# Expert tiles of 256 rows with gate and up computed transposed, and the tile table by products

### What does this kernel compute?

```python
router_probs = jax.nn.softmax(x_flat @ gate_w, axis=-1)
top_k_probs, top_k_idx = jax.lax.top_k(router_probs, TOP_K)          # TOP_K = 2 of E = 8
top_k_probs = top_k_probs / jnp.sum(top_k_probs, axis=-1, keepdims=True)
gate_up = jnp.einsum('nd,edh->enh', x_flat, gate_up_w)               # d = 256, h = 2 * 512
hidden = jax.nn.silu(gate_up[..., :F]) * gate_up[..., F:]
expert_out = jnp.einsum('enf,efd->end', hidden, down_w)              # f = 512, d = 256
output = sum of the two chosen experts' rows, weighted by top_k_probs
```

### What was edited?

A tile is now 256 rows; 64 such tiles are followed by 8 of 128 rows, one for each expert's odd block at most. Each partition holds two list entries, so a wide tile has two gathers and two scatters, and its scatters wait for those of the tile before, not for each other. Gate and up are computed transposed: a 128x128 block of weights is stationary and x streams 256 columns, so the hidden tile comes out with f on partitions, in four blocks, and its transposes are gone. Silu, the product and the split work on one block of 128 x 256 at a time. The down products of a tile follow in the same tile, behind the transpose of x for the next one. The table is made by broadcast products and reductions in place of a loop over experts.

```diff
     tokens = images * SEQ
     cap = -(-tokens // 128) * 128
-    tiles = (2 * tokens + E * 127) // 128
-    tiles = -(-tiles // Tile.UNROLL) * Tile.UNROLL
-    return tokens, cap, tiles, (E - 1) * cap + tiles * 128
+    most = (2 * tokens + E * 127) // 128
+    big = -(-(most - E) // 2)
+    big = -(-big // Tile.UNROLL) * Tile.UNROLL
+    return tokens, cap, big, big + E, E * cap + 256 * big
...
             ch(v.tensor_tensor(ncnt[:, :], run[0:1, :], c0, ALU.subtract))
             ch(v.tensor_scalar(ntile[:, :], ncnt[:, :], 1.0 / 128, 127.0 / 256, ALU.mult, ALU.add))
             ch(v.tensor_scalar(ntile[:, :], ntile[:, :], MAGIC, -MAGIC, ALU.add, ALU.add))
-            ch(v.tensor_copy(tend[:, :], ntile[:, :]))
-            for e in range(1, E):
-                ch(v.tensor_tensor(tend[:, e:e + 1], tend[:, e - 1:e], ntile[:, e:e + 1], ALU.add))
-
-            ch(v.tensor_tensor(toff[:, :], tend[:, :], ntile[:, :], ALU.subtract))
-            ch(v.scalar_tensor_tensor(toff[:, :], toff[:, :], -128.0, c0, ALU.mult, ALU.add))
-            ch(v.tensor_tensor(tstep[:, 1:E], toff[:, 1:E], toff[:, 0:E - 1], ALU.subtract))
-            idx = cst[0:1, C_BASE + E:C_BASE + E + tiles]
-            ch(v.tensor_scalar(trow[:, :], idx, 128.0, toff[:, 0:1], ALU.mult, ALU.add))
-            ch(v.tensor_scalar(texp[:, :], idx, 0.0, None, ALU.mult))
-            for e in range(1, E):
-                ch(v.tensor_scalar(tge[:, :], idx, tend[:, e - 1:e], None, ALU.is_ge))
-                ch(v.tensor_tensor(texp[:, :], texp[:, :], tge[:, :], ALU.add))
-                ch(v.scalar_tensor_tensor(trow[:, :], tge[:, :], tstep[:, e:e + 1], trow[:, :], ALU.mult, ALU.add))
+            ch(v.tensor_scalar(took[:, 0, :], ntile[:, :], 0.5, -0.25, ALU.mult, ALU.add))
+            ch(v.tensor_scalar(took[:, 0, :], took[:, 0, :], MAGIC, -MAGIC, ALU.add, ALU.add))
+            for k, sel, n, size in groups:
+                ch(v.tensor_tensor(tsum[:, :, :], upper, bcast(took[:, k, :], 1, E), ALU.mult))
+                ch(v.tensor_reduce(out=tend[:, k, 1:E + 1], in_=tsum[:, :, :], axis=AX.X, op=ALU.add))
+                if k == 0:
+                    ch(v.tensor_scalar(tend[:, 0, :], tend[:, 0, :], float(big), None, ALU.min))
+                    ch(v.tensor_tensor(took[:, 0, :], tend[:, 0, 1:E + 1], tend[:, 0, 0:E], ALU.subtract))
+                    ch(v.scalar_tensor_tensor(took[:, 1, :], took[:, 0, :], -2.0, ntile[:, :], ALU.mult, ALU.add))
+                    ch(v.scalar_tensor_tensor(toff[:, 0, 0:E], tend[:, 0, 0:E], -256.0, c0, ALU.mult, ALU.add))
+                else:
+                    ch(v.scalar_tensor_tensor(toff[:, 1, 0:E], took[:, 0, :], 256.0, c0, ALU.mult, ALU.add))
+                    ch(v.scalar_tensor_tensor(toff[:, 1, 0:E], tend[:, 1, 0:E], -128.0, toff[:, 1, 0:E], ALU.mult, ALU.add))
+                ch(v.tensor_scalar(toff[:, k, E:E + 1], tend[:, k, E:E + 1], -size, float(E * cap), ALU.mult, ALU.add))
+                ch(v.tensor_tensor(tstep[:, k, :], toff[:, k, 1:E + 1], toff[:, k, 0:E], ALU.subtract))
+                ch(v.tensor_tensor(tge[:, sel, :], bcast(idx[:, sel], 2, E), bcast(tend[:, k, 1:E + 1], 1, n), ALU.is_ge))
+                ch(v.tensor_scalar(trow[:, sel], idx[:, sel], size, toff[:, k, 0:1], ALU.mult, ALU.add))
+            ch(v.tensor_reduce(out=texp[:, :], in_=tge[:, :, 0:E - 1], axis=AX.X, op=ALU.add))
+            for k, sel, n, size in groups:
+                ch(v.tensor_tensor(tge[:, sel, :], tge[:, sel, :], bcast(tstep[:, k, :], 1, n), ALU.mult))
+            ch(v.tensor_reduce(out=tpart[:, :], in_=tge[:, :, :], axis=AX.X, op=ALU.add))
+            ch(v.tensor_tensor(trow[:, :], trow[:, :], tpart[:, :], ALU.add))
...
-            nc.gpsimd.indirect_dma_start(out=xg[:, i.place(ROWS), :], out_offset=None, in_=x2_dram, in_offset=rows(i)) \
-                .then_inc(x_in[i.place(ROWS)], 16)
+            for b in range(wide(i)):
+                nc.gpsimd.indirect_dma_start(out=xg[:, i.place(ROWS), b, :], out_offset=None, in_=x2_dram, in_offset=rows(i, b)) \
+                    .then_inc(x_in[i.place(ROWS)], 16)
 
         def body(i, n):
             if has(i.next(AHEAD), n):
                 fetch(i.next(AHEAD))
-            upto(pool, act_y, i.v + 1)
-            upto(pool, added, i.v * 16)
-            pool.sem_inc(held, 1)
-            nc.gpsimd.indirect_dma_start(out=out, out_offset=rows(i), in_=y_sb[:, i.place(2), :], in_offset=None,
-                                         bounds_check=tokens - 1, oob_is_err=False, compute_op=ALU.add) \
-                .then_inc(added, 16)
+            upto(pool, added, blocks(i) * 16)
+            for b in range(wide(i)):
+                upto(pool, act_y, blocks(i) + b + 1)
+                pool.sem_inc(held, 1)
+                nc.gpsimd.indirect_dma_start(out=out, out_offset=rows(i, b), in_=y_sb[:, i.place(2), b, :], in_offset=None,
+                                             bounds_check=tokens - 1, oob_is_err=False, compute_op=ALU.add) \
+                    .then_inc(added, 16)
...
         def transpose_x(i):
-            upto(pe, x_in[i.place(ROWS)], i.laps(ROWS) * 16)
+            upto(pe, x_in[i.place(ROWS)], fetched(i))
             upto(pe, act_xh, i.v)
             upto(pe, dve_xl, i.v)
             for c in range(DC):
-                last = nc.tensor.transpose(xt_b[:, blk(c)], xg[:, i.place(ROWS), blk(c)], ident[:, :])
+                for b in range(wide(i)):
+                    at = 256 * c + 128 * b
+                    last = nc.tensor.transpose(xt_b[:, at:at + 128], xg[:, i.place(ROWS), b, blk(c)], ident[:, :])
             last.then_inc(pe_xt, 1)
 
-        def down(i):
-            e = pe.value_load(tile_expert[0:1, bass.ds(i.v, 1)], min_val=0, max_val=E - 1)
-            upto(pe, act_hh, i.v + 1)
-            upto(pe, dve_hl, i.v + 1)
-            upto(pe, act_y, i.v)
-            n = 0
-            for c in range(FC):
-                for a, w in ((hh, dn[0]), (hh, dn[1]), (hl, dn[0])):
-                    n += 1
-                    last = mm(y_b[:, 0:D], a[:, i.place(2), c, :], w[:, bass.ds(e, 1), c, :],
-                              start=(n == 1), stop=(n == 3 * FC))
-            last.then_inc(pe_y, 1)
-
-        def body(i, n):
-            e = pe.value_load(tile_expert[0:1, bass.ds(i.v, 1)], min_val=0, max_val=E - 1)
-            k = i.place(2)
+        def gate_up(i, e):
             upto(pe, act_xh, i.v + 1)
             upto(pe, dve_xl, i.v + 1)
-            upto(pe, dve_hid, i.v - 1)
-            for bank, lo, done in ((gate_b, 0, pe_g), (up_b, F, pe_u)):
-                m = 0
-                for c in range(DC):
-                    for a, w in ((xh, gu[0]), (xh, gu[1]), (xl, gu[0])):
-                        m += 1
-                        last = mm(bank[k][:, :], a[:, k, c, :], w[:, bass.ds(e, 1), c, lo:lo + F],
-                                  start=(m == 1), stop=(m == 3 * DC))
-                last.then_inc(done, 1)
+            k, n = i.place(2), 128 * wide(i)
+            for f in range(FC):
+                for bank, first, free, done in ((gate_b[f % 2], 0, act_silu, pe_g), (up_b[f % 2], F, dve_hid, pe_u)):
+                    upto(pe, free, i.v * FC + f - 1)
+                    lo = first + f * 128
+                    m = 0
+                    for c in range(DC):
+                        for a, w in ((xh, gu[0]), (xl, gu[0]), (xh, gu[1])):
+                            m += 1
+                            last = mm(bank[:, 0:n], w[:, bass.ds(e, 1), c, lo:lo + 128], a[:, k, c, 0:n],
+                                      start=(m == 1), stop=(m == 3 * DC))
+                    last.then_inc(done, 1)
+
+        def down(i, e):
+            upto(pe, act_y, blocks(i))
+            for c in range(FC):
+                upto(pe, act_hh, i.v * FC + c + 1)
+                upto(pe, dve_hl, i.v * FC + c + 1)
+                for b in range(wide(i)):
+                    for m, (a, w) in enumerate(((hh, dn[0]), (hh, dn[1]), (hl, dn[0]))):
+                        last = mm(y_b[b][:, 0:D], a[:, c, blk(b)], w[:, bass.ds(e, 1), c, :],
+                                  start=(c == 0 and m == 0), stop=(c == FC - 1 and m == 2))
+                    if c == FC - 1:
+                        last.then_inc(pe_y, 1)
+
+        def body(i, n):
+            e = expert.pop("next") if "next" in expert else expert_of(i)
+            gate_up(i, e)
             if has(i.next(1), n):
                 transpose_x(i.next(1))
-            if has(i.next(-1), n):
-                down(i.next(-1))
-            upto(pe, dve_hid, i.v + 1)
-            upto(pe, act_hh, i.v)
-            upto(pe, dve_hl, i.v)
-            for c in range(FC):
-                last = nc.tensor.transpose(ht_b[:, blk(c)], hid[:, blk(c)], ident[:, :])
-            last.then_inc(pe_ht, 1)
+                if (i.k + 1) % Tile.UNROLL:
+                    expert["next"] = expert_of(i.next(1))
+            down(i, e)
 
...
+        def silu(i, f):
```

(173 more changed lines are left out.)

### What did one profiled run look like?

One profiled execution on the slowest core, in us unless ns is written; L12 is line 12 of the kernel. 1 busy time (PEld: TensorE's weight loads), 2 busy tenths in 40 slices (PEclk: granted clock), 3 DMA queues, 4 the chain that ended last, 5 costly groups with the idle time before them and its releaser, 6 DMA issues. The chain is left out here.

```text
span 2406.0 us, 46759 instructions
## 1 busy us (share of the span) xinstructions
PE 2069.0 (86%) x11964; PEld 1061.3 (44%) x12049; DVE 1573.6 (65%) x4036; ACT 1211.6 (50%) x2360; POOL 910.8 (38%) x894
## 2 busy tenths in 40 slices
PE   4789999899898898998999989871099999999997
PEld 2333444443343443443344433321066666666665
DVE  4477898887887887887888898841633333333332
ACT  1256566566555665665656666650444444434443
POOL 2222242332323423333333234133245555555554
PEclk9899999999999999999999998985599999999999
DMA  2322322322222322223222232201533333333332
GB/s 90 91 67 58 89 87 70 93 72 84 74 80 68 84 72 83 83 70 88 67 81 81 66 85 73 66 27 57 180 48 55 56 53 55 54 54 55 52 55 36
DMA packets 181072, 171.87 MB, mean 71 GB/s; under 512 B 40002, under 2 KB 169620, under 8 KB 180884
## 3 DMA queue, kind: packets, MB, share of 16 engines
q1 hardware_dynamic: 150612, 134.81, 19.4%
q0 software_dynamic: 30272, 34.80, 9.1%
HBM read 100.70 MB, written 68.93 MB: 71 GB/s over the span
## 5 line engine op out<-in xcount | busy, mean ns | idle before, releaser
L1148 DVE TENSOR_REDUCE mxs<-bank 128x1 f32<-128x512 f32 x1024 | 697.0, 684 | 199.9 <-PE bank L494 186.3
L824 ACT ACTIVATE pt<-bank 128x512 f32<-128x512 f32 x1024 | 589.0, 593 | 385.9 <-PE bank L503 383.5
L494 PE MATMUL bank<-ks,qs 96*128 96x512 bf16 x1024 | 401.5, 393 | 89.9 <-DVE mxs L1148 70.4
L503 PE MATMUL bank<-qs,ks 99*128 99x512 bf16 x1024 | 397.3, 389 | 8.9 <-ACT pt L824 8.4
L1698 POOL DMA_INDIRECT out<-y_sb,ids x136 | 214.6, 1578 | 272.6 <-DMA out<-y_sb,ids 194.9
L512 PE MATMUL bank<-pt,v_sb 128*32 128x512 f32 x2048 | 280.8, 621 | 0.0
L494 PEld LDWEIGHTS bank<-ks,qs 96*128 96x128 bf16 x1024 | 103.5, 101 | 359.7 <-DVE mxs L1148 247.4
L975 POOL DMA_INDIRECT list_dram<-pay,slot_i x130 | 138.3, 1064 | 253.2 <-DVE pay L1273 218.7
L1823 DVE TENSOR_TENSOR hid_e<-bank,act_g 128x512 f32<-128x512 f32 x136 | 94.1, 692 | 210.2 <-PE bank L1744 210.2
L1827 DVE TENSOR_TENSOR hl<-bank,hh 128x512 bf16<-128x512 f32 x136 | 94.1, 692 | 210.2 <-ACT hh L1797 210.2
L1744 PE MATMUL bank<-gu_l,xh 128*128 x544 | 206.7, 380 | 23.0 <-issue 21.5
(11 more groups left out here) (283 smaller groups left out, 3519.0 us busy)
## 6 DMA issues: line engine op xcount, KB each, us to landing
qs<-qk_dram SPq DMA_DIRECT2D x128, 128.0 KB, 2.5
ks<-qk_dram SPq DMA_DIRECT2D x64, 192.0 KB, 3.2
xt<-x_t SPq DMA_DIRECT2D x16, 512.0 KB, 4.1
h_dram<-h_sb SPq DMA_DIRECT2D x16, 512.0 KB, 3.8
qs<-qk_dram SPq DMA_DIRECT2D x128, 64.0 KB, 2.2
ks<-qk_dram SPq DMA_DIRECT2D x64, 128.0 KB, 3.2
hw<-h_dram SPq DMA_DIRECT2D x16, 512.0 KB, 4.5
out<-hw SPq DMA_DIRECT2D x16, 512.0 KB, 3.0
```

The costliest lines, as they stand in the source:

```text
L494: mm(score[u % 2][:, :], qs[0:QK, h, blk(t)], ks[0:QK, h, :], start=True, stop=True) \
L503: mm(scoret[u % 2][:, :], ks[0:QK + MROWS, h, blk(t)], qs[0:QK + MROWS, h, :], start=True, stop=True).then_inc(s("pe_st"), 1)
L824: f(pt[:, t % 2, j, :], scoret[u % 2][:, :], ACT.Exp).then_inc(s("act_exp"), 1)
L1148: v.reduce_max(mxs[:, t, g * GH + j:g * GH + j + 1], score[u % 2][:, :], AX.X).then_inc(s("dve_mx"), 1)
```

### What were the times without the change?

| what | before |
|---|---|
| median of 3 runs | 2406.64 us |
| the profiled execution, its own time | 2407.87 us |
| its span in the profile | 2406.0 us |
| TensorE busy over the span | 2069.0 us (86%) |
| first gate product of the expert part starts | 1741.46 us |
| table work on VectorE, between two weight splits on the chain | 1709.48 to 1720.15 us |
| silu, 128x512 | 597 ns |
| x high part from PSUM on ScalarE, 128x256 | 383 ns |
| product of gate and up on VectorE, 128x512 | 692 ns |
| scaled result to SBUF on ScalarE, 128x256 | 473 ns |

### Faster or slower?

Change in run time: -3.0%.

The changed kernel takes 2333.74 us (median of 4 runs, 2332.09 to 2338.3), against 2405.58 us before; the ratio is 0.9702, with a 95% interval of 0.9684 to 0.972.

What follows compares the result with a forecast made beforehand. The prediction took TensorE to bound the 136 expert tiles. From 2406.6 us it took 65 for hidden transposes, added 6 for narrow tiles and took 3 for the table, rounded to 2344 us, range 2316 to 2376.

Steps and rivals of the forecast that it cites:

- TensorE bounds them: In the 136 expert tiles from 1741 us on, TensorE was said to set the time, busy 241.31 of 250 us.
- Only the hidden transposes really go: In the 64 wide tiles, gate and up cost the same and the hidden tile's transposes vanish: 65 us gained.
- The forecast's own sum: For a wide tile: 8.29 us of TensorE work plus 0.19 us of issue, 8.48 us against 9.50 for two old tiles.
- carried over as issue: In each tile, about 0.19 us of the 4.75 us period beyond TensorE's 4.56 us, kept once per wide tile.
- The rival, scatters that do not overlap: On GpSimd, a wide tile's two scatters run in series: 9.8 us a tile, ending near 2415 us; chance of slower 0.06.
- the landing: In GpSimd's scatters, landing takes about 3.2 us past an issue of 1.58 us; two in flight need 6.4 us.
- The narrow tiles: The eight 128-row tiles at the end serialise silu, product and split: 5.5 us each, 6 us lost.
- The table: Ahead of the expert tiles, the table's 10.7 us on the chain gets fewer but wider operations: 3 us gained.

### Why was the prediction right, and in what it was wrong?

The forecast was 2344 us with a range of 2316 to 2376; 2333.74 was measured. The direction and the size hold, the size in part by luck: the forecast took TensorE's stream for the only limit of a tile, and the change happened to lift two others of nearly the same length along with it.

**The main cause.** Before the change three limits lay within about 0.2 us of each other in a tile of 128 rows: TensorE's stream of 4.56 us; the wait in TensorE's queue (hidden tile, its transposes, the read of the next expert's number from memory, next gate product), 4.67 us around and about 0.5 us more once in a lap of eight tiles; and the chain of scatters, about 3.8 us to the landing and 0.9 us of issue, 4.7 to 4.8 us. The change relieves all three: no hidden transposes to stream or to wait for, the number read once for 256 rows and ahead of the down products, and two scatters in flight. What remains is TensorE's stream, 8.30 us for 256 rows in the chain and 8.36 us on average against 2 x 4.77.

What shows it: in the kernel before, leaving out three of four hidden transposes alone gave a ratio of 0.9989 (0.9968 to 1.001) to that kernel's own time, reading the number ahead of the down products alone 0.999 (0.9974 to 1.0007), and two chains of scatters alone (odd tiles added into a second tensor, so that a scatter waits only for the one two tiles back) 0.9972 (0.9957 to 0.9986). Early reading and two chains together gave 0.9922, and with the three transposes out as well 0.9809 (0.978 to 0.9839). With the second scatter of a tile made to wait for the first again, the changed kernel took 2419.75 us, more than the 2400.62 us of the kernel before beside it. That the early read has its share in the changed kernel is carried over from these runs of the old one; it was not undone there.

**"TensorE bounds them."** This step failed. TensorE was busy 97% of the stretch, and the chain of waits followed it, but its stream was 4.56 us of a tile of 4.77, and the 0.2 us of idle time came from the other two limits. Without three of its four hidden transposes the kernel before took 4.76 us a tile.

**"Only the hidden transposes really go", 65 us.** The number nearly fits and the reason doesn't. The 64 wide tiles took 536.5 us from the first gate product to that of the first narrow tile, 8.38 each where 8.48 was forecast. The forecast's own sum held more than the transposes: of its 1.02 us a tile they are 0.88, and most of the rest is the idle time of 0.19 us counted once for 256 rows and not twice. That idle time, carried over as issue, was the visible part of the other two limits, and nearly all of it went.

**The rival, scatters that do not overlap.** Here 9.8 us a tile and 2415 us were forecast. The two do not belong together: in the forecast's own sum 9.8 us give about 2429 us, and the bare 9.56 us about 2413 us. With the second scatter made to wait, 9.67 us and 2419.75 us were measured, between the two. The forecast put the landing at 3.2 us past the issue; it is about 2.2 us, and 0.9 us more are GpSimd's own before the next scatter starts. The greater fault is that this chain was taken for a risk of the new kernel only: in the kernel before, a scatter started 4.78 us after the other, released by its landing, in a tile of 4.75 us, so the chain was already as long as the tile.

**The narrow tiles** were forecast at 5.5 us and took 6.3 us: product, copy and difference take about 1 us a block in strict order. From the first narrow gate product to TensorE's last product it was 50.4 us for eight; at the old 4.77 us eight tiles are 38 us, and the old kernel's own end adds some 4 us to that, so about 8 us were lost where 6 were forecast. The wide tiles gained about 74 us (64 times the difference of 2 x 4.77 and 8.38) where 65 were forecast; less the 8 that is 66 us, and the expert part has 67.0.

**The table** was forecast to gain 3 us. It fell from 10.7 to 8.4 us, but from its end to the first gate product it is 24.0 us now and was 21.3, so nothing of it is left at that point. All profiles repeat it: 20.4 to 21.3 us in the seven with the old tiles, 23.8 to 24.0 us in the three with the new ones. In the changed kernel the chain from the table to the gate product goes through a list read of 5.74 us and a gather of 4.40 us, before it went through the last load of the down weights, 6.96 us; what part of this makes the difference was not tried.

The Trainium skill, DMA: Bandwidth & Descriptors, "Anatomy of one DMA — SWDGE (gpsimd) path", puts a DMA issued from GpSimd at about 2.0 us and its bytes over 436 GB/s, with most of the 2.0 us the wait for the write's receipt. For 128 rows of 1 KB that is an estimate of 2.3 us; the scatters here, which add to what is in DRAM, took 3.8 us to the landing, and the measurement decides. The same page of the Trainium skill, "Rules for kernel authors", says that a write to the same bytes is lost when it lands between the read and the write of an adding DMA, so a wait for the earlier DMA's semaphore belongs between them; no run here shows a lost addition. A token occurs once in an expert's list, which is why the two scatters of one tile can be in flight together.

### What carries over to other kernels?

Where an engine is busy 97% and every tile still has the same small idle time, look for loops with nearly the same period before pricing work taken off that engine: add up each chain of waits around one tile, the DMA's landing and the queue's own waits and reads included. With limits this close, single edits gained next to nothing here (ratios 0.9972 to 0.999) and all of them together did (0.9809), so relieve them together, or test by relieving all but one. A wait for a landing that can't be removed can be shared by a larger unit of work.

### What did the runs show of the hardware that was not expected?

In the changed kernel with eight more transposes in each wide tile of the unrolled loop, TensorE idled about 3 us at each of five laps between 1800 and 2250 us, besides the transposes' own 0.87 us a tile; the changed kernel without them idled about 0.4 us. In the DMA view from 1800 to 2250 us of that run (queue, kind: packets, MB, share) stands

```profile
q8 instruction: 51, 0.84, 0.8%
```

and in that of the changed kernel

```profile
q8 instruction: 11, 0.18, 0.2%
```

The growth of instruction traffic goes with the idle laps; that it causes them was not tried. In the 40 us from 1900 us, behind an idle lap of 2.92 us, the granted clock was 0.93 on average and the first 48 gate and up products took 8.31 us in place of 5.24; the changed kernel had 1.00, the upper of the two levels, from 1740 to 2300 us.
